# Cross-attention stage: loads reordered, start of the stage rearranged, context rows reversed by the host

### What does this kernel compute?

```python
x = x + _L0_xattn_ref(_layernorm(x), ctx, ctx, conv_w, conv_b, bn_gamma, bn_beta)
...                                   # L0 attention and L0 feed-forward
x = x + _L1_xattn_ref(_layernorm(x), ctx, decay, W_in, b_in, W_out, b_out, gamma, beta)
...                                   # L1 attention and L1 mixture of experts

# x: (16, 64, 512), ctx: (16, 1601, 512), all float32
def _L0_xattn_ref(x1, x2, x1_2, ...):
    energy = einsum('bcn,bmn->bcm', x1, x2)
    attn = softmax(energy, axis=-1)
    attn = attn / (1e-9 + attn.sum(axis=1, keepdims=True))
    x_r = einsum('bcm,bmn->bcn', attn, x1_2)
    t = x1 - (einsum('oc,bcn->bon', conv_w, x_r) + conv_b[None, :, None])
    ...                               # batch norm over (batch, features), gamma, beta, relu
    return x1 + x_r_out
def _L1_xattn_ref(Z, kv, decay, ...):
    K = sigmoid(decay)
    x = einsum('btd,ed->bte', kv, W_in) + b_in
    ...                               # states: s = K * s + x_t over the 1601 rows
    summary = mean(einsum('btd,ed->bte', states, W_out) + b_out, axis=1)
    return layer_norm(Z + summary) * gamma + beta
```

### What was edited?

- The queue of loads has another order. At the start the first half of x goes first, then the first chunk of the columns, then the other half. Afterwards the columns of pair p+2 stand ahead of the rows of batches 2p+3 and 2p+4, where before the columns of pair p+1 stood behind the rows of batch 2p+1.
- Statistics and normalisation of x run in two halves, and the transposes of x stand between the energy chunks of the first pair.
- GpSimd begins to add the normalised x to x when all eight pieces are there; take_out waits for its piece instead of the first softmax for all.
- The host reverses the context along its 1601 rows, for both layouts. The scan's result is then in order: it goes through a line in HBM to partitions by DMA, and the small matmuls and the flip go.
- For the last pair the second weighted sum stands ahead of the attention product.

The names of semaphores are left out of the diff.

```diff
--- before.py
+++ after.py
@@ -301,7 +301,8 @@
     xt = sb("xt", [P, NP, D])
     ctT = sb("ctT", [P, 3, 2, KC, 512])
     ctL = sb("ctL", [P, 2, 2, KC, ML])
-    E = sb("E", [P, M + T - 1])
+    E = sb("E", [P, M])
+    wc = sb("wc", [P, MT])
     a2 = sb("a2", [P, MT, P])
     wz = sb("wz", [P, MT, 32])
     wrow_out = sb("wrow_out", [P, 2, D])
@@ -321,7 +322,7 @@
     kk = sb("kk", [P, 2])
 
     wrow = E
-    wrev = colr[:, :, 0]
+    wline = nc.dram_tensor("wline", [M], F32, kind="Internal").ap()
     en = ps("en", [P, 2048])
     ring = [ps(f"ring{i}", [P, 512]) for i in range(2)]
     out = ps("out", [P, 512])
...
@@ -353,37 +354,54 @@
     with nc.Block() as block:
         @block.sync
         def _(sp):
-            xv = w["x"].rearrange("(a b) t n -> (b t) a n", b=2)
-            for q in range(2):
+            def load_x(q):
+                xv = w["x"].rearrange("(a b) t n -> (b t) a n", b=2)
                 half = slice(q * NP // 2, (q + 1) * NP // 2)
                 sp.dma_start(g.X[:, half, :], xv[:, half, :]).then_inc(s_x[q], 16)
+
+            def load_columns(p, c):
+                if p >= 1 and c < 3:
+                    sp.wait_ge(s_ec, 4 * (p - 1) + c + 1)
+                if p >= 2 and c == 3:
+                    sp.wait_ge(s_ec, 4 * (p - 1))
+                if c < 3:
+                    sp.dma_start(ctT[:, c].rearrange("p h k n -> p (h k n)"), w["ctxT"][p, c]).then_inc(s_T[c], 16)
+                else:
+                    sp.dma_start(ctL[:, p % 2].rearrange("p h k n -> p (h k n)"), w["ctxL"][p])\
+                        .then_inc(s_T[3 + p % 2], 16)
+
+            def load_rows(b):
+                if b >= CS:
+                    sp.wait_ge(s_ws, b - CS + 1)
+                    sp.wait_ge(s_out, (b - CS) // 2 + 1)
+                main = w["ctx"][b, 0:MF * P, :].rearrange("(p i) n -> p i n", i=MF)
+                sp.dma_start(ctx[:, b % CS, 0:MF, :], main).then_inc(s_C[b % CS], 16)
+                sp.dma_start(ctx[0:ML, b % CS, MF, :], w["ctx"][b, MF * P:M, :]).then_inc(s_C[b % CS], 16)
+
+            load_x(0)
+            load_columns(0, 0)
+            load_x(1)
+            for c in range(1, 4):
+                load_columns(0, c)
+            load_rows(0)
+            for c in range(4):
+                load_columns(1, c)
+            load_rows(1)
+            load_rows(2)
             for p in range(NP):
                 for c in range(4):
-                    if p >= 1 and c < 3:
-                        sp.wait_ge(s_ec, 4 * (p - 1) + c + 1)
-                    if p >= 2 and c == 3:
-                        sp.wait_ge(s_ec, 4 * (p - 1))
-                    if c < 3:
-                        sp.dma_start(ctT[:, c].rearrange("p h k n -> p (h k n)"), w["ctxT"][p, c]).then_inc(s_T[c], 16)
-                    else:
-                        sp.dma_start(ctL[:, p % 2].rearrange("p h k n -> p (h k n)"), w["ctxL"][p])\
-                            .then_inc(s_T[3 + p % 2], 16)
-                for b in (2 * p, 2 * p + 1):
-                    if b >= CS:
-                        sp.wait_ge(s_ws, b - CS + 1)
-                        sp.wait_ge(s_out, (b - CS) // 2 + 1)
-                    main = w["ctx"][b, 0:MF * P, :].rearrange("(p i) n -> p i n", i=MF)
-                    sp.dma_start(ctx[:, b % CS, 0:MF, :], main).then_inc(s_C[b % CS], 16)
-                    sp.dma_start(ctx[0:ML, b % CS, MF, :], w["ctx"][b, MF * P:M, :]).then_inc(s_C[b % CS], 16)
+                    if p + 2 < NP:
+                        load_columns(p + 2, c)
+                for b in (2 * p + 3, 2 * p + 4):
+                    if b < 2 * NP:
+                        load_rows(b)
 
         @block.gpsimd
         def _(pool):
             pool.memset(cw[:], 0.0).then_inc(s_pch, 1)
-            pool.memset(wrow[:, 0:T - 1], 0.0).then_inc(s_wz, 1)
             pool.memset(wz[:], 0.0).then_inc(s_wz, 1)
-
+            pool.wait_ge(s_xn, NP)
             for p in range(NP):
-                pool.wait_ge(s_xn, p + 1)
                 pool.tensor_tensor(g.X[:, p, :], g.X[:, p, :], xt[:, p, :], ALU.add).then_inc(s_xt, 1)
             for p in range(1, NP, 2):
                 pool.wait_ge(s_y, p + 1)
@@ -393,38 +411,47 @@
         @block.vector
         def _(dve):
             ch = Chain(dve, s_dch)
-            for p in range(NP):
-                if p % (NP // 2) == 0:
-                    dve.wait_ge(s_x[p // (NP // 2)], 16)
-                nc.vector.bn_stats(st[:, p, :], g.X[:, p, :]).then_inc(s_stat, 1)
-            dve.wait_ge(s_stat, NP)
-            for p in range(NP):
-                nc.vector.bn_aggr(mv[:, p, :], st[:, p, :]).then_inc(s_stat, 1)
-            dve.wait_ge(s_stat, 2 * NP)
-            nc.vector.tensor_scalar(sd[:], mv[:, :, 1], LN_EPS, None, ALU.add).then_inc(s_stat, 1)
-            dve.wait_ge(s_sd, 1)
-            ch.link(nc.vector.reciprocal(rstd[:], sd[:]))
-            for p in range(NP):
-                nc.vector.tensor_scalar(xt[:, p, :], g.X[:, p, :], mv[:, p, 0:1], rstd[:, p:p + 1],
-                                        ALU.subtract, ALU.mult).then_inc(s_xn, 1)
-
+            H = NP // 2
+
+            def statistics(q):
+                dve.wait_ge(s_x[q], 16)
+                for p in range(q * H, (q + 1) * H):
+                    nc.vector.bn_stats(st[:, p, :], g.X[:, p, :]).then_inc(s_stat, 1)
+                dve.wait_ge(s_stat, (2 * H + 1) * q + H)
+                for p in range(q * H, (q + 1) * H):
+                    nc.vector.bn_aggr(mv[:, p, :], st[:, p, :]).then_inc(s_stat, 1)
+                dve.wait_ge(s_stat, (2 * H + 1) * q + 2 * H)
+                half = slice(q * H, (q + 1) * H)
+                nc.vector.tensor_scalar(sd[:, half], mv[:, half, 1], LN_EPS, None, ALU.add).then_inc(s_stat, 1)
+
+            def normalise(q):
+                half = slice(q * H, (q + 1) * H)
+                dve.wait_ge(s_sd, q + 1)
+                ch.link(nc.vector.reciprocal(rstd[:, half], sd[:, half]))
+                for p in range(q * H, (q + 1) * H):
+                    nc.vector.tensor_scalar(xt[:, p, :], g.X[:, p, :], mv[:, p, 0:1], rstd[:, p:p + 1],
+                                            ALU.subtract, ALU.mult).then_inc(s_xn, 1)
+
+            statistics(0)
+            normalise(0)
+            statistics(1)
+            normalise(1)
             dve.wait_ge(s_k, 1)
             ch.link(nc.vector.tensor_scalar(kk[:, 1:2], kk[:, 0:1], 1.0, None, ALU.add))
             ch.link(nc.vector.reciprocal(kk[:, 0:1], kk[:, 1:2]))
-            dve.wait_ge(s_wz, 1)
-            nc.vector.tensor_tensor_scan(wrow[:, T - 1:], bc(kk[:, 0:1], P, M), bc(g.ones[:, 0:1], P, M), 0.0,
+            nc.vector.tensor_tensor_scan(wrow[:], bc(kk[:, 0:1], P, M), bc(g.ones[:, 0:1], P, M), 0.0,
                                          ALU.mult, ALU.add).then_inc(s_wr, 1)
             dve.wait_ge(s_wr, 1)
-            nc.vector.tensor_reduce(g.wtot[:], wrow[:, T - 1:], AX.X, ALU.add).then_inc(s_wt, 1)
-            dve.wait_ge(s_wp, 1)
-            nc.vector.tensor_copy(wrev, wsb[:, 0:MT]).then_inc(s_wc, 1)
-            dve.wait_ge(s_wf, 1)
-            dve.wait_ge(s_wz, 2)
-            nc.vector.tensor_copy(wz[:, :, 0], wsb[:, 16:16 + MT]).then_inc(s_w, 1)
+            nc.vector.tensor_reduce(g.wtot[:], wrow[:], AX.X, ALU.add).then_inc(s_wt, 1)
+
+            def spread_weights():
+                dve.wait_ge(s_wc, 32)
+                dve.wait_ge(s_wz, 1)
+                nc.vector.tensor_copy(wz[:, 0:MF, 0], wc[:, 0:MF])
+                nc.vector.tensor_copy(wz[0:ML, MF, 0:1], wc[0:ML, MF:MT]).then_inc(s_w, 1)
 
             def soft_max(p):
                 if p == 0:
-                    dve.wait_ge(s_xt, NP)
                     dve.wait_ge(s_cw, 8 * 16)
                     for h in range(2):
                         ch.link(nc.vector.memset(cw[h * T:(h + 1) * T, 2 * T + h:2 * T + h + 1], 1.0))
@@ -456,6 +483,7 @@
                     ins.then_inc(s_a2, 1)
 
             def take_out(p):
+                dve.wait_ge(s_xt, p + 1)
                 dve.wait_ge(s_out, p + 1)
                 nc.vector.scalar_tensor_tensor(xt[:, p, :], xt[:, p, :], vec[:, 0:1], out[:],
                                                ALU.subtract, ALU.subtract).then_inc(s_oc, 1)
@@ -464,6 +492,7 @@
 
             dve.wait_ge(s_xnt, NP)
             soft_max(0)
+            spread_weights()
             for p in range(NP):
                 take_a2(p)
                 if p + 1 < NP:
@@ -504,8 +533,10 @@
             for n, src in enumerate((w["conv_b"], w["bn_gamma"], w["bn_beta"])):
                 for h in range(2):
                     act.dma_start(vec[h * T:(h + 1) * T, n:n + 1], src.rearrange("(c o) -> c o", o=1)).then_inc(s_cw, 16)
-            act.wait_ge(s_stat, 2 * NP + 1)
-            nc.scalar.activation(sd[:], sd[:], ACT.Sqrt).then_inc(s_sd, 1)
+            for q in range(2):
+                act.wait_ge(s_stat, (q + 1) * (NP + 1))
```

(42 more changed lines are left out.)

### What does the profiler show before the change?

How to read it: one execution, slowest core, us unless ns; L and a number is a source line. 1 busy time by engine, 2 the same in 40 slices (tenths; PEclk the granted TensorE clock), 3 DMA queues, 4 the chain that set the end, 5 groups by cost and what they waited for, 6 DMA issues and landing times. The chain is left out here.

```text
span 1354.3 us, 14595 instructions
## 1 busy us (share of the span) xinstructions
PE 1134.4 (84%) x5667; PEld 691.6 (51%) x5682; DVE 607.2 (45%) x1267; ACT 394.3 (29%) x629; POOL 66.6 (5%) x83
## 2 busy tenths in 40 slices
PE   2888669668885999999967764789977999999997
PEld 1422223222233766666643332565544788888886
DVE  5221112112125345344356897498973544444443
ACT  2000000000013656544337772133332222222221
POOL 4000000000001000000000026100000000000000
PEclk9798889779897899999988997679987999999999
DMA  7946955875626013000010000400001111111001
GB/s 307 381 164 280 378 221 223 344 288 213 277 99 249 0 63 125 1 1 0 1 57 0 1 1 0 172 1 1 1 1 47 47 47 47 47 47 48 0 0 63
DMA packets 18116, 143.62 MB, mean 106 GB/s; under 512 B 3216, under 2 KB 3216, under 8 KB 11264
## 3 DMA queue, kind: packets, MB, share of 16 engines
q1 hardware_dynamic: 17136, 142.52, 26.5%
q10 hardware_dynamic: 912, 0.17, 0.1%
HBM read 140.45 MB, written 2.10 MB: 105 GB/s over the span
## 5 line engine op out<-in xcount | busy, mean ns | idle before, releaser
L580 PE MATMUL a_en<-a_ctT,a_xnT 128*64 128x512 f32 x384 | 102.7, 686 | 69.6 <-DMA a_ctT<-in_ctxT 69.6
L1705 DVE TENSOR_TENSOR f_hl<-f_hp,f_hh 128x512 fp32r<-128x512 f32 x36 | 24.9, 692 | 163.2 <-ACT f_hh L1743 163.2
L580 PEld LDWEIGHTS a_en<-a_ctT,a_xnT 128*64 128x64 f32 x384 | 29.2, 158 | 126.9 <-DMA a_ctT<-in_ctxT 71.0
L623 PE MATMUL a_out<-a_ctx,a_a 128*64 128x512 f32 (+1 forms) x416 | 91.1, 594 | 0.0
L1734 ACT ACTIVATE f_sa<-f_a 128x512 f32<-128x512 f32 x36 | 21.5, 598 | 233.3 <-PE f_a L1756 233.3
L450 DVE TENSOR_SCALAR a_colr<-a_ring 128x6 f32<-128x6 f32 (+1 forms) x40 | 6.4, 160 | 173.0 <-PE a_ring L596 172.9
L523 ACT ACTIVATE a_E<-a_en,a_nmax 128x1601 f32<-128x1601 f32 x8 | 12.8, 1596 | 225.8 <-DVE a_nmax L434 225.8
L773 DVE TENSOR_REDUCE b_nmax<-b_sc 128x1 f32<-128x512 f32 x64 | 44.2, 691 | 70.0 <-PE b_sc L882 70.0
L900 PEld LDWEIGHTS b_av<-b_vT,b_wT 128*128 128x128 f32 x512 | 62.7, 193 | 22.6 <-ACT b_wT L826 19.3
L900 PE MATMUL b_av<-b_vT,b_wT 128*128 128x64 f32 x512 | 71.2, 283 | 0.0
L819 ACT ACTIVATE b_wts<-b_sc,b_nmax 128x512 f32<-128x512 f32 x64 | 44.0, 687 | 63.6 <-DVE b_nmax L773 63.6
(11 more groups left out here) (316 smaller groups left out, 2127.3 us busy)
## 6 DMA issues: line engine op xcount, KB each, us to landing
a_ctT<-in_ctxT SPq DMA_DIRECT2D x24, 2048.0 KB, 19.8
a_ctx<-in_ctx SPq DMA_DIRECT2D x16, 3072.0 KB
exp_raw<-in_m SPq DMA_DIRECT2D x27, 512.0 KB, 4.5
b_tern_raw<-in_f SPq DMA_DIRECT2D x4, 2048.0 KB, 7.2
a_ctL<-in_ctxL SPq DMA_DIRECT2D x8, 260.0 KB, 24.5
a_ctx<-in_ctx SPq DMA_DIRECT2D x16, 130.0 KB
X<-in_x SPq DMA_DIRECT2D x2, 1024.0 KB, 8.8
e_wqkv<-in_wqkv SPq DMA_DIRECT2D x1, 1536.0 KB, 6.5
```

The lines of the kernel that those rows point to most:

```text
L580: last = nc.tensor.matmul(en[h * T:(h + 1) * T, 512 * c:512 * c + chunk_cols(c)], xnT[:, k, b * T:(b + 1) * T], moving(p, h, c, k), start= ...
L623: last = nc.tensor.matmul(out[h * T:(h + 1) * T, :], a2[0:rows, i, h * T:(h + 1) * T], ctx[0:rows, (2 * p + h) % CS, i, :], start=(i == 0) ...
L1705: V.tensor_tensor(hl[:, j % 2, c, :], hp[:, u % 2, :], hh[:, j % 2, c, :].bitcast(F32), ALU.subtract)\
```

### How long did it take before?

| | |
|---|---|
| time, median of 3 runs | 1358.02 us (1356.89 to 1360.35) |
| profiled execution, time | 1355.99 us |
| profiled execution, span | 1354.3 us |
| TensorE matmul busy | 1134.4 us, 84% |
| VectorE busy | 607.2 us, 45% |
| ScalarE busy | 394.3 us, 29% |
| GpSimd busy | 66.6 us, 5% |
| mean granted TensorE clock | 0.914 of full speed |
| moved by DMA | 143.62 MB, mean 106 GB/s |
| energies, PE idle before them | 69.6 us, ended by the load of ctT |

### What did the forecast say?

The prediction took TensorE and the loads to take turns, TensorE waiting for columns issued late. Gains of 69.6 + 8 + 10 less 3 lost, about 85 us, gave 1273 us, range 1258 to 1294 us.

### Did it help?

The edit saved 6.4% of the run time.

The changed kernel takes 1271.59 us (median of 4 runs, 1267.32 to 1276.99) against 1358.72 us before, a ratio of 0.9361, 95% interval 0.932 to 0.9403. That is 87 us less. The profiled executions stand at 1265.6 and 1354.3 us of span, 88.7 us apart.

What follows compares the result with a forecast made beforehand.

Steps and rivals of the forecast that it cites:

- the clock term: First energies after each wait, run at a fallen clock: 1 to 1.5 us less for each of six pairs, 8 us.
- the start: Before the first pair's attention columns: energies begin near 28 us, first columns near 48 instead of 59.1 us, 10 us gained.
- The wait: Steady state: columns issued ahead of the rows land during the attention product, taking away TensorE's waits of 69.6 us.
- Whether the loads fit: Each pair: 13.1 MB at 395 GB/s takes 33 us, fitting behind TensorE's 36 us with little to spare.
- The strongest way to the other side: Late rows move the 69.6 us wait to the attention product; weights' transfers hold first exponential 10 us: 1366 us; slower, 0.02.
- the weights' way through HBM: At the start: the weights' transfers through HBM should land before the first columns come, near 48 us.
- The tail: Last pair: the last weighted sum, 3.6 us, no longer beside VectorE's work, delays the attention product: 3 us lost.

### Why was the prediction right?

The main cause: the loads stood in the queue in an order that blocked them. With the order alone changed, the kernel took 1273.0 us against 1356.1; with the order alone put back in the changed kernel, 1348.9 us. So the order gives 83 of the 87 us. All the rest of the change together, with the old order, took the kernel from 1356.1 to 1348.9 us, about 7 us. The two add up to 3 us more than was measured, as much as the kernel before differs between its two sets of runs (1358.7 and 1356.1 us).

Term by term, from the two profiled executions:

| step | forecast | measured |
|---|---|---|
| waits of TensorE for the next pair's columns (the loads of ctT) go | -69.6 us | -69.6 |
| matmuls at a fallen clock behind the waits go | -8 | -13.2 |
| first attention columns come earlier | -10 | -7.1 (59.10 to 52.05 us) |
| second weighted sum of the last pair ahead of the attention product | +3 | +1.8 (38.9 to 40.7 us from the last pair's columns to the next stage) |
| later stages | 0 | -0.6 |
| sum | -85 | -88.7 of span |

The 69.6 us and their reason were read from the trace. That the total came out within 2 us is in part luck: the clock term was 5.2 us too small and the start 2.9 us too large, and the medians are 87 us apart where the two profiled executions are 88.7.

**The wait.** The forecast read that the columns' buffers had long been free and that the rows ahead of them in the queue waited for the attention product. That holds: after the change TensorE is busy for all of the 236.45 us between its first and last attention columns. The trace of the kernel before shows the wait standing in the issuing queue: the attention product of a pair ended at 137.3 us, the rows that waited for it were issued at 137.4 us, and the columns behind them at 138.25 us, though the energies had left their buffers by 121.5 us. The Trainium skill says the same in "DMA: Bandwidth & Descriptors", section "Anatomy of one DMA — SWDGE (gpsimd) path", namely that DMA engines do not wait on semaphores and that any such wait stands on the sequencer that issues, ahead of dispatch; by that rule the loads behind the waiting one are late as well, and the trace agrees.

**Whether the loads fit.** The forecast put 33 us of loads beside 36 us of TensorE's work. The loads were right: when TensorE was given 5.2 us less to do for each pair, the period stopped at 32.7 us, 13.1 MB at 400 GB/s. TensorE's work was 33.4 us, since its clock no longer fell. The room is thus at most 0.7 us in a pair, not 3; at the 395 GB/s of the changed kernel's own pairs, 13.1 MB take 33.2 us. It was enough: no wait for rows appeared in the changed kernel. The strongest way to the other side had them take over the whole wait, about 11.5 us a pair; with the room taken away by the shorter attention product they cost 1.5 to 1.6 us in each of three pairs. (Its price of 1366 us is not the sum of its terms, which give 1273 + 69.6 + 8 + 10, about 1361 us.) On that rate the Trainium skill, in "DMA: Bandwidth & Descriptors", section "Where 436 GB/s comes from", gives a ceiling of 435 GB/s for the path into SBUF; an estimate by it would be 30 us for a pair. The same section says that for transfers between HBM and SBUF the HBM side binds, at about 358 GB/s; an estimate by that would be 37 us, and the loads would not fit. Over whole pairs this case shows 394 to 412 GB/s on the one core that runs, so the measured rate decides: it lies under the one figure and over the other.

**The clock.** This term was mis-sized: 13.2 us instead of 8. In the six waits of the kernel before the granted clock was 0.63 to 0.75 of full speed on average, so it fell from the upper of its two levels (1.2 and 2.4 GHz) while TensorE stood idle, and in the first energies behind a wait it was still 0.58 to 0.67; the energies took 686 ns a record, against 613 after, while other matmuls kept their 594 ns. The first sixteen energies after a wait took 5.4 to 6.2 us against 3.65 at full clock, about 2.3 us for each of six waits, where the forecast had put 1 to 1.5. The Trainium skill, in "TensorE: Matmul & The Clock Gate", section "What's actually happening", says that the default state is the slow one and activity releases it; the trace agrees.

**The start.** This step failed in part: the weights' way through HBM was to land within the time of the first energies. It did not. ScalarE issues that store behind its eight copies of the transposed x, and these wait for transposes that now stand between the energies, so a scan that was done at 31.9 us was stored at 43.7 us; it landed some 5 us later. The first exponential, whose input was there at 45.8 us, began at 49.7, 3.9 us late, behind that landing and the issue of the two loads. With the exponential freed of that wait the first attention columns came at 48.6 instead of 52.05 us, against the forecast's 48; the next stage began 2.6 us earlier.

**The tail.** The last weighted sum now runs ahead of the attention product instead of beside VectorE's work. It costs 1.8 us, not 3: the kernel with the old tail and the new order of loads needed 38.9 us from the last pair's columns to the next stage, the changed one 40.7.

### What carries over to other kernels?

Where several kinds of loads share a queue, put them in the order in which their buffers come free, not in the order in which their data belong together: one load that waits holds back all behind it, and the profile here showed this as TensorE idle while the DMA engines were full (share 0.99), after a time in which they were half idle (0.60). No run put the two kinds of loads into queues of their own, so whether that would do as much is not shown. Before counting on the gain, set the bytes of one round over the sustained rate (not the best slice) against the compute of one round, with the compute at its clock without waits; here the two were 32.7 to 33.2 and 33.4 us. Each wait also costs the slow work after it, here 2.3 us on top of 11.5.

### What did the runs show of the hardware?

A small transfer can take as long to land as a large one. With the load queue full, the 6.4 KB of the weights were stored to HBM in about 5 us; loads of 512 KB in later stages of the same kernel, where the DMA engines are busy a tenth of the time, land in 4.8 us (median). The loads that spread the weights over partitions were issued at 48.77 us and landed near 57.6 us, 9 us later. No run made these small transfers beside a quiet queue, so how much of their time the full queue costs is not shown.

The time also varies. With half the attention product left out these loads took 14 us (50.09 to 64.49 us), though that product comes only at 81 us and the kernels are the same up to there; with the old order of loads put back they also took 14 us (50.42 to 64.06 us). In the changed kernel's profiled execution TensorE had energies to do meanwhile. In those other two VectorE stood at the weights so long that TensorE waited 5.6 and 3.5 us. That is a cost of this route that the small matmuls did not have. It may be part of why the four runs of the changed kernel lie 10 us apart; that is not shown.
